# A fused attention and feed-forward kernel on eight cores: another prologue, with transposes of the first two units on TensorE and the scratch copy of the weights spread over three units

**Trace summary.** The page is one execution under the profiler, slowest core; times in us unless marked ns, Lnnn a source line. Parts: engine busy times, 40 slices in busy tenths (PEclk is TensorE's granted clock), DMA queues, the critical chain, the costliest instruction groups (busy, mean ns, idle before and its releaser), DMA issues.

```text
span 2406.2 us, 31057 instructions; the slowest of 8 cores (2391.6 to 2406.2 us)
## 1 busy us (share of the span) xinstructions
PE 2238.3 (93%) x10272; PEld 1008.1 (42%) x10272; DVE 988.6 (41%) x1697; ACT 632.1 (26%) x832; POOL 204.5 (8%) x564
## 2 busy tenths in 40 slices
PE   0367799999999999999999999999999999999998
PEld 0122344444444444444444444444444444444443
DVE  1513325344352534445353534436254443525212
ACT  0021132322323232322313232231323223232211
POOL 1001110101000010101001010100101010010100
PEclk9779999999999999999999999999999999999999
DMA  9169935345543535346453544444554444434240
GB/s 213 23 113 206 211 110 175 105 150 159 147 145 109 177 104 166 107 148 171 129 173 97 169 110 157 126 132 163 132 179 111 152 119 146 147 108 147 88 158 35
DMA packets 218701, 331.86 MB, mean 138 GB/s; under 512 B 144688, under 2 KB 144688, under 8 KB 218544
## 3 DMA queue, kind: packets, MB, share of 16 engines
q1 hardware_dynamic: 73728, 268.47, 33.5%
q10 hardware_dynamic: 135600, 34.14, 8.0%
q0 software_dynamic: 9216, 27.27, 7.0%
HBM read 277.39 MB, written 46.14 MB: 134 GB/s over the span
## 4 chain that ended last, share of the span: by engine, by line
PE 90%; DMA 6%; ACTq 2%; DVE 1%; ACT 1%; issue 1%; POOL 0%; SPq 0%; DVEq 0%; POOLq 0%
PE pf L400 28%; PE pf L382 26%; PE pf L386 26%; PE pa L319 7%; DMA gu<-wgu 3%; PE pa L359 2%; ACTq L619 2%; DMA scr_gu<-gu 1%; DMA xT<-xh 1%; DMA x<-x 1%; ACT xh L612 0%; DVE bn L449 0%; PE pa L347 0%; DVE bn L450 0%; ACTq L631 0%
## 5 line engine op out<-in xcount | busy, mean ns | idle before, releaser
L382 PE MATMUL pf<-xT,gu 128*128 128x512 bf16 x3072 | 732.8, 382 | 73.9 <-DMA xT<-xh 36.3
L386 PE MATMUL pf<-xT,gu 128*128 128x512 bf16 x3072 | 729.1, 380 | 0.0
L400 PE MATMUL pf<-wd_sb,h 128*128 128x512 bf16 x3072 | 665.6, 379 | 0.0
L521 DVE TENSOR_TENSOR h<-silu,pf 128x512 bf16<-128x512 bf16 x384 | 264.0, 688 | 829.9 <-PE pf L386 667.1
L658 ACT ACTIVATE silu<-pf 128x512 bf16<-128x512 f32 x384 | 228.9, 596 | 990.5 <-PE pf L382 967.9
L382 PEld LDWEIGHTS pf<-xT,gu 128*128 128x128 bf16 x3072 | 300.6, 98 | 443.9 <-issue 87.9
L386 PEld LDWEIGHTS pf<-xT,gu 128*128 128x128 bf16 x3072 | 301.8, 98 | 366.6 <-issue 7.1
L400 PEld LDWEIGHTS pf<-wd_sb,h 128*128 128x128 bf16 x3072 | 300.7, 98 | 362.3
L319 PE MATMUL pa<-xT,wqkv_sb 128*128 128x512 bf16 x768 | 178.9, 388 | 75.5 <-DMA xT<-xh 75.5
L531 DVE TENSOR_TENSOR x<-y,x 128x1024 f32<-128x1024 f32 x64 | 78.3, 1224 | 306.2 <-ACT y L671 306.2
L234 POOL TENSOR_SCALAR stats<-stats 128x1 f32<-128x1 f32 (+1 forms) x112 | 25.6, 228 | 2007.3 <-DVE stats L452 2006.1
(11 more groups left out here) (38 smaller groups left out, 617.0 us busy)
## 6 DMA issues: line engine op xcount, KB each, us to landing
gu<-scr_gu SPq DMA_DIRECT2D x360, 512.0 KB, 3.8
x<-x SPq DMA_DIRECT2D x64, 512.0 KB, 5.0
out<-x SPq DMA_DIRECT2D x64, 512.0 KB, 2.6
gu<-wgu POOLq DMA_DIRECT2D x24, 512.0 KB, 15.9
scr_gu<-gu SPq DMA_DIRECT2D x24, 512.0 KB, 9.6
wqkv_sb<-wqkv POOLq DMA_DIRECT2D x12, 512.0 KB, 8.6
wd_sb<-wd POOLq DMA_DIRECT2D x24, 256.0 KB, 18.8
wo_sb<-wo POOLq DMA_DIRECT2D x4, 512.0 KB, 12.0
```

The lines of the kernel that those rows point to most:

```text
L382: ins = eng.matmul(g[:], gu[:, o:o + 128], half(xT3, kc), start=(kc == 0), stop=(kc == KC - 1))
L386: ins = eng.matmul(u[:], gu[:, o:o + 128], half(xT3, kc), start=(kc == 0), stop=(kc == KC - 1))
L400: ins = eng.matmul(pf[m % 4][:], h[:, 512 * kc + 128 * j:512 * kc + 128 * j + 128], wd[:, D * kc + 512 * hf:D * kc + 512 * hf + 512], star ...
L521: eng.tensor_mul(half(h, k), half(silu, k % 2), pf[2 * (k % 2) + 1][:]).then_inc(v_h, 1)
```

**Old kernel.**

| what | before |
|---|---|
| median of 3 runs | 2403.53 us (2403.05 to 2849.6) |
| the profiled execution: its time, and the span of its slowest core | 2407.82 us, 2406.2 us |
| spans of the 8 cores | 2391.6 to 2406.2 us |
| PE busy | 2238.3 us (93%) |
| DVE, ACT, POOL busy | 988.6, 632.1, 204.5 us |
| PE busy per 20 us, from 0 to 160 us | 0, 0, 0, 11.50, 8.32, 0, 7.48, 8.69 |
| the same from 160 to 300 us | 20.00, 17.71, 10.70, 13.67, 12.88, 14.46, 17.24 |
| DMA share per 20 us, from 0 to 160 us | 0.87, 1.03, 1.08, 0.46, 0.00, 0.00, 0.55, 0.97 |
| the same from 160 to 300 us | 0.49, 1.02, 1.03, 1.04, 1.04, 1.03, 0.68 |
| PE from 300 to 420 us | busy all 120 us, granted clock 1.00, DMA share 0.39 to 0.52 |
| PE, longest waits | 75.5 us for transposes ahead of projections, 36.3 us for them ahead of gate/up, 32.5 us for int32 weight loads |

**Task.**

```python
# x: (32, 2048, 1024) float32; layernorm without learned weights
def attn(x):
    Q, K, V = x @ Wq + bq, x @ Wk + bk, x @ Wv + bv       # 1024 x 1024
    # segments of 512 rows; head h (64 wide) takes rows h % 4, h % 4 + 4, ... of its segment
    scores = sum_over_head_dim(Qs * Ks) * 64 ** -0.5       # one score per row and head
    probs = softmax(scores, over the 128 rows of the segment)
    out[...] = probs * Vs                                  # zero at all other (row, head) pairs
    return out @ Wo + bo
def ffn(x):                                                # weights int32, times 1/127
    return (silu(x @ wg.T) * (x @ wu.T)) @ wd.T            # 1024 -> 3072 -> 1024
x = x + layernorm(attn(layernorm(x)))
x = x + layernorm(ffn(layernorm(x)))
```

**Modification.** Unit 0 and unit 1 transpose their normalized rows by TensorE, with an identity matrix, into PSUM (`pe_turn`), and ScalarE copies them out (`turn_evict`); DMA transposes begin with unit 2's. The small statistics of unit 0 are worked out row tile by row tile rather than by four. The down weights are loaded before chunk 4 of unit 0 (20 of 24), and the bias `bo` after the transposes. The scratch tensor is filled in thirds: chunks 16 to 23 are written in unit 0, 8 to 15 in unit 1, 0 to 7 in unit 2; what isn't yet in it is read again as int32 with a cast, so that unit 1 loads 16 casting chunks and unit 2 loads 8. Unit 1's projections stand ahead of unit 0's first chunk, in other PSUM banks, and its further attention four chunks earlier.

```diff
@@ -136,6 +146,27 @@
         g_l3 = sem("gl3")
         g_l4 = sem("gl4")
+        def cast(n):
+            return n % HCN < HCN - 8 * (n // HCN)
+        def keeps(n):
+            return cast(n) and n % HCN >= HCN - 8 * (n // HCN + 1)
+        def turn(a, third, j):
...
         def xT_cols(t, j):
             return t[:].rearrange("p (c s) -> p c s", s=512)[:, :, 128 * j:128 * j + 128]
+        def landed(n):
+            return sum(1 for m in range(n % RING, n + 1, RING) if cast(m) == cast(n))
+        def stores(n):
+            return sum(1 for m in range(n % RING, n + 1, RING) if keeps(m))
         def xh_slot(j):
             return xh[:, D * j:D * j + D]
...
-                    s = k % RING
+                    eng.wait_ge(d_st[s], 16 * stores(n))
                     eng.dma_start(out=gu[:, 2 * D * s:2 * D * s + 2 * D], in_=scr_gu[k]).then_inc(d_gu[s], 16)
+                def keep_gu(p, k):
+                    n = HCN * p + k
+                    s = n % RING
+                    eng.wait_ge(d_gi[s], 16 * landed(n))
+                    eng.dma_start(out=scr_gu[k], in_=gu[:, 2 * D * s:2 * D * s + 2 * D]).then_inc(d_st[s], 16)
                 for u in range(2):
                     for j in range(4):
                         load_x(u, j)
-                for k in range(HCN):
-                    s = k % RING
-                    eng.wait_ge(d_g0[s], 16 * (k // RING + 1))
-                    eng.dma_start(out=scr_gu[k], in_=gu[:, 2 * D * s:2 * D * s + 2 * D]).then_inc(d_st[s], 16)
-                    if 8 <= k < 12 and units > 2:
-                        load_x(2, k - 8)
-                for s in range(RING):
-                    eng.wait_ge(d_st[s], 16 * (HCN // RING))
+                for k in range(16, HCN):
+                    if k == 20 and units > 2:
+                        for j in range(4):
+                            load_x(2, j)
+                    keep_gu(0, k)
                 for p in range(units):
-                    if p + 1 < units:
-                        for k in range(RING):
-                            load_gu(p + 1, k)
-                    for j in range(3):
-                        store(p, j)
-                    if p + 1 < units:
-                        for k in range(RING, HCN):
-                            load_gu(p + 1, k)
-                            if k == 8:
-                                store(p, 3)
-                            if k in (10, 13, 16, 19) and p + 3 < units:
-                                if k == 10:
-                                    eng.wait_ge(d_o[p % 3], 64 * (p // 3 + 1))
-                                load_x(p + 3, (k - 10) // 3)
-                store(units - 1, 3)
+                    for k in range(HCN):
+                        if p + 1 < units:
+                            if not cast(HCN * (p + 1) + k):
+                                load_gu(p + 1, k)
+                            if keeps(HCN * (p + 1) + k):
+                                keep_gu(p + 1, k)
+                        if k == 3:
+                            for j in range(3):
+                                store(p, j)
+                        if k == 8:
+                            store(p, 3)
+                        if k in (10, 13, 16, 19) and p + 3 < units:
+                            if k == 10:
+                                eng.wait_ge(d_o[p % 3], 64 * (p // 3 + 1))
+                            load_x(p + 3, (k - 10) // 3)
                 for s in range(3):
                     n = len([p for p in range(units) if p % 3 == s])
...
-                def load_gu0(k):
-                    s = k % RING
-                    if k >= RING:
-                        eng.wait_ge(t_gu, k - RING + 1)
-                        eng.wait_ge(d_st[s], 16 * (k // RING))
-                    eng.dma_start(out=gu[:, 2 * D * s:2 * D * s + 2 * D], in_=wgu_d[k]).then_inc(d_g0[s], 16)
+                def load_gu(p, k):
+                    n = HCN * p + k
+                    s = n % RING
+                    if n >= RING:
+                        eng.wait_ge(t_gu, n - RING + 1)
+                        if stores(n - RING):
+                            eng.wait_ge(d_st[s], 16 * stores(n - RING))
+                    eng.dma_start(out=gu[:, 2 * D * s:2 * D * s + 2 * D], in_=wgu_d[k]).then_inc(d_gi[s], 16)
...
@@ -278,73 +328,114 @@
                 load_attn(0)
                 for k in range(RING):
-                    load_gu0(k)
-                for k in range(8):
-                    eng.dma_start(out=wd[:, D * k:D * k + D], in_=wd_d[k]).then_inc(d_wd, 16)
+                    load_gu(0, k)
                 eng.wait_ge(v_one, 1)
-                l1(0)
-                l2(0)
-                l3(0)
+                for j in range(4):
+                    l1(0, j, 1)
+                    load_wd(2 * j)
+                    load_wd(2 * j + 1)
                 if units > 1:
-                    l1(1)
+                    for j in range(4):
+                        l1(1, j, 1)
+                        for k in range(8 + 3 * j, 11 + 3 * j):
+                            load_wd(k)
+                l2(0, 0, 1)
+                l2(0, 1, 1)
+                l3(0, 0, 1)
+                l2(0, 2, 1)
+                l3(0, 1, 1)
+                l2(0, 3, 1)
+                l3(0, 2, 1)
+                l3(0, 3, 1)
+                for k in range(RING, HCN):
+                    load_gu(0, k)
+                    if k == 15 and units > 1:
+                        l2(1, 0, 4)
+                    if k in (14, 16, 18, 20):
+                        load_wd(13 + k // 2)
                 for p in range(units):
                     a = p + 1
-                    if p == 0:
-                        for k in range(RING, HCN):
-                            load_gu0(k)
-                            if k >= 8:
-                                eng.dma_start(out=wd[:, D * k:D * k + D], in_=wd_d[k]).then_inc(d_wd, 16)
-                            if k == 19 and a < units:
-                                l2(a)
-                    elif a < units:
-                        l2(a)
-                    if a < units:
-                        l3(a)
+                    more = a < units
+                    ints = [k for k in range(HCN) if more and cast(HCN * a + k)]
+                    if p and more:
+                        l2(a, 0, 4)
+                    for k in ints[:RING]:
+                        load_gu(a, k)
+                    if more:
+                        l3(a, 0, 4)
                     if a % 4 == 3 and a + 1 < units:
                         eng.wait_ge(t_w, 8 * a + 8)
                         eng.wait_ge(t_gu, HCN * (p + 1))
                         load_attn((a + 1) // 4)
                     l4(p, 0)
                     if p + 2 < units:
-                        l1(p + 2)
+                        l1(p + 2, 0, 4)
                     l4(p, 1)
                     l4(p, 2)
                     l4(p, 3)
+                    for k in ints[RING:]:
+                        load_gu(a, k)
             @block.tensor
             def _(eng):
+                def pe_turn(a, third, j):
+                    i = turn(a, third, j)
+                    if third:
+                        eng.wait_ge(a_x3, 4 * a + j + 1)
+                    else:
+                        eng.wait_ge(a_x1, 4 * a + j + 1)
+                    if i < 12:
+                        if i >= 2:
+                            eng.wait_ge(a_cp, i - 1)
+                        dst = pt[i % 2]
+                    else:
+                        eng.wait_ge(v_w, 16)
+                        dst = pt[2 + j]
+                    for c in range(KC):
+                        ins = eng.transpose(dst[:, 128 * c:128 * c + 128], xh_slot(j)[:, 128 * c:128 * c + 128], ident[:])
+                    ins.then_inc(t_t, 1)
...
                     g, u = pf[2 * (k % 2)], pf[2 * (k % 2) + 1]
-                    if p == 0:
-                        eng.wait_ge(d_g0[s], 16 * (k // RING + 1))
-                    else:
-                        eng.wait_ge(d_gu[s], 16 * ((n - HCN) // RING + 1))
+                    eng.wait_ge((d_gi if cast(n) else d_gu)[s], 16 * landed(n))
                     if k == 0:
-                        for j in range(4):
-                            eng.wait_ge(d_t[j], 32 * p + 32)
+                        if p < 2:
+                            eng.wait_ge(a_cp, 4 * p + 12)
+                        else:
+                            for j in range(4):
+                                eng.wait_ge(d_t[j], 32 * (p - 2) + 32)
+                        if p == 0:
+                            eng.wait_ge(a_v, 2 * min(units, 2))
...
@@ -403,37 +496,55 @@
                     ins.then_inc(t_d, 1)
                 eng.wait_ge(d_c, 48)
+                for j in range(4):
+                    pe_turn(0, 0, j)
                 proj_q(0, 0)
                 proj_k(0, 0)
-                proj_v(0, 0)
                 proj_q(0, 1)
```

(217 more changed lines are left out.)

58 lines of the change are left out of this document (34 added, 24 removed).

**Outcome.** Change in run time: -3.2%.

The kernel takes 2327.36 us, median of 4 runs (2324.59 to 2327.89), against 2404.41 us for the kernel before (4 runs): ratio 0.9679, 95% interval 0.966 to 0.9698, so 3.2% or 77 us faster. The profiled execution took 2324.59 us; its cores span 2317.4 to 2323.0 us, where those of before spanned 2391.6 to 2406.2 us.

The account below looks back on a forecast made before the run. It took TensorE to set the time from about 290 us on, so all gain comes from the starved prologue before: 2403 - 80 (unit 0's earlier down groups) + 17 (paid by units 1 and 2) = 2340 us, range 2312 to 2370.

Parts of the forecast that it names:

- an earlier start without DMA transposes: Prologue: with TensorE transposes, projections start at 32 to 35 us, not 68.50, and unit 0's chunks near 100 us, not 142.
- a shorter first stage: Unit 0's chunks: about 110 us, so its down groups start near 210 us instead of 289.99.
- a price in unit 1: Unit 1's chunks: 16 casting loads, eight with a write, 4.8 us of DMA against 3.46 of matmuls, about 14 us lost.
- The projections start at 32 to 35 us instead of 68.5: Prologue: TensorE transposes, with the rows' small loads landed at about 21 us, bring the first projection forward by 36 us.
- the second unit's row loads then hold VectorE for some 5 us: Prologue, after the projections start: this wait leaves about 30 of the 36 us gained.
- From there to the first chunk about 12 us less: Unit 0's attention to first chunk: row tiles and no DMA transposes save about 12 us; copies and early projections take some back.
- the DMA transpose of 16.94 us: Placed between unit 0's attention and its first chunk; dropping it was part of the 12 us saving there.
- Unit 0's chunks take 110 us: Unit 0's chunk stage: 14 us for the first four, about 4 each for chunks 4 to 15, about 6 each for 16 to 23.
- about 6 each for the eight with a write: Unit 0's chunks 16 to 23: they need both casting load and scratch write, about 6 us each.
- Units 1 and 2 pay 14 and 3 us: Later chunk stages: casting loads and writes moved there cost unit 1 about 14 us and unit 2 about 3 us.
- The way to a slower kernel: Casting chunks keep 7.1 us by load latency; units 1 and 2 lose 73 us: 2434 us. Slower by over 2%: chance 0.02.

**Why the prediction was right, and where its terms were off.**

**The main cause.** The kernel is 77 us faster (2404.41 to 2327.36 us), and half of that goes with the transposes of the first two units on TensorE: with DMA transposes put back alone the kernel took 2365.61 us, 38 us more. In the first 60 us the DMA engines are full with weight loads; before, one transpose alone held ScalarE's queue for 23.17 us, and the first projection came at 68.5 us on the slowest core. With TensorE it comes at 28.2 us, and the first chunk 44 us earlier (88.3 against 132.3 us, medians of the cores). With DMA transposes alone put back it comes at 129.0 us, 41 us later. In that run the same DMA transpose took 43.0 us at most and 3.1 us at least. Part of the 41 us may be due to the early down weights, for in that run the first projection comes 10 us later than before the change (79.6 against 69.7 us), with the DMA engines full for longer; a kernel with DMA transposes and late down weights was not run.

The Trainium skill, "Advanced Engine Details and Errata", section X-Bar Transpose (TRN2), says that transposing DMAs are as fast as regular ones. No run here times a plain transfer beside a transpose of the same size; what the runs show is that one transpose lands in 3.1 us after the weight loads and in 24.2 to 43.0 us among them. The Trainium skill's page "VectorE: DVE Perf Modes", in the rules for kernel authors, advises TensorE for a 128x128 transpose whose result may lie in PSUM; the trace agrees: eight of them, one row tile, take 0.61 to 1.01 us here and ScalarE's copy out of PSUM 1.02 us.

**The second cause** is DMA work taken out of unit 0's chunks. They took 148.5 us before and 101.5 us after. With the down weights put back among the chunk loads alone the kernel took 2342.47 us, 15 us more; with the whole scratch copy in unit 0 as well, 2352.15 us, 25 us more. But with the scratch copy alone put back it took 2329.49 us, not to be told from the changed kernel. Unit 0's chunks then took 117.2 us, 15.7 us more, and unit 1's 97.1 us and not 106.9, so 9.8 us came back. The thirds move a cost; the early down weights remove one, loaded while the DMA engines had nothing to do (share 0.00 from 80 to 120 us before, and 0.00 from 60 to 80 us with the down weights late, where the changed kernel has 0.79).

The transposes, and the down weights and scratch copy together, put back separately, sum to 38 + 25 = 63 us, if they may be added. Some 14 us are left for the early projections of unit 1, the new order and the row-tile statistics. With down weights and scratch copy both put back, unit 0's chunks took 138.6 us, 10 us less than before; the 48 projection matmuls that left this stage are worth 10.4 us. That is an argument and no test: with these projections woven into the chunks again the kernel took about 2345 us, but that edit also kept GpSimd from issuing loads for 15 us.

**The steps of the prediction.** It forecast 2340 us, range 2312 to 2370, and 2327 us lies in it. The mechanisms held: an earlier start without DMA transposes, a shorter first stage, a price in unit 1. Several sizes did not hold, and one agreement is partly luck.

- *The projections start at 32 to 35 us instead of 68.5, and the second unit's row loads then hold VectorE for some 5 us, so that about 30 us remain.* The projections started at 27.8 us (69.7 us before, medians), 42 us earlier and not 36. PE then waited 6.2 us for VectorE's product, which stood behind those loads. The wait was right, the start was forecast 4 to 7 us too late.
- *From there to the first chunk about 12 us less, some of it given back; the first chunk near 100 us, not 142.* From the first projection to the first chunk it took 61 us instead of 64 (medians of the cores' own lengths), with the wait of 6.2 us and unit 1's projections inside. The saving at the first chunk was forecast as 42 us and measured as 44 us. But nearly all of it was the earlier start, where the prediction had 30 us from the start and 12 us from this stretch: two errors cancelled. Both ends of that saving were forecast about 10 us too late: the first chunk came at 88.3 us, and before the change at 132.3 us. One step had a row in the wrong place: the DMA transpose of 16.94 us begins at 140.70 us and is unit 1's. Before the change the first chunk's matmuls ran ahead of it, after 36.27 us of waiting for unit 0's, and it held the projections of unit 1:

```profile
132.52 3.57 PE L382 MATMUL pf<-xT,gu 128*128 128x512 bf16 x8 [36.27 <-DMA xT<-xh]
...
157.89 6.26 PE L319 MATMUL pa<-xT,wqkv_sb 128*128 128x512 bf16 x16 [7.04 <-DMA xT<-xh]
```

  In the changed kernel ScalarE's copies were the last link: it applies, TensorE turns, ScalarE copies, 3.5 us a row tile:

```profile
75.97 1.23 ACT L752 ACTIVATE xh<-x,stats 128x1024 bf16<-128x1024 f32 x1
78.56 1.02 ACT L763 ACTIVATE xT<-pt 128x1024 bf16<-128x1024 bf16 x1 [1.36 <-PE pt L395]
79.48 1.23 ACT L752 ACTIVATE xh<-x,stats 128x1024 bf16<-128x1024 f32 x1
82.07 1.02 ACT L763 ACTIVATE xT<-pt 128x1024 bf16<-128x1024 bf16 x1 [1.36 <-PE pt L395]
```

- *Unit 0's chunks take 110 us: 14 for the first four, about 4 each for chunks 4 to 15, about 6 each for the eight with a write.* They took 101.5 us. On the slowest core the first four took 16.1 us. Chunks 4 to 15 took 3.7 us each, or 3.45 us without the output projections between them, which is the matmuls' own 2 x 1.73 us. The last eight took 4.9 us each: this term, forecast at 6 us, is the largest error, some 9 us. The 4.9 us are near the bandwidth estimate for load and write, 3.2 + 1.6 = 4.8 us, but only on average: the first two of the eight still ran at 3.5 us, and the ring's turns of four below take 21.6 to 22.7 us, so 5.4 to 5.7 us a chunk. The chain of waits in the changed kernel shows this stage, the only one of unit 0 where load and write still alternate:

```profile
146.30 1.74 PE pf L479 x8
148.57 13.42 DMA gu<-wgu
162.05 9.28 DMA scr_gu<-gu
171.86 11.81 DMA gu<-wgu
183.73 9.78 DMA scr_gu<-gu
```

- *Units 1 and 2 pay 14 and 3 us.* Unit 1 paid 9.8 us, unit 2 nothing (97.1 us before and after). The reason held for unit 1: with its writes moved to later units its chunks took 97.1 us, and the loss appeared in unit 2 (108.2 us), which then had 16 casting loads and eight writes. Unit 2 paid nothing in the changed kernel because its first four pairs of load and write ran under unit 1's down groups. Left out of the sum were 1.8 us for transposes between unit 0's down groups.
- *The way to a slower kernel, every casting chunk at 7.1 us because latency sets the ring.* It fell: without writes a casting chunk costs no more than its matmuls, in unit 0 as in unit 1. The 7.1 us go with writes and down weights in the same stage: with both put back, unit 0's chunks took 138.6 us again, against 101.5 us.

Summed: forecast 42 + 38 - 17 = 63 us, measured 44 + 47 - 12 = 79 us by the cores' medians. The forecast was 13 us too slow, nearly all of it in unit 0's chunks and in what units 1 and 2 pay.

**What to carry to other kernels.**

At the head of a kernel, where every weight is still to be loaded, keep small transfers that something waits for off the DMA engines, even if the same transfer is cheap later; an idle TensorE can turn a row tile there in 1 us, plus 1 us of ScalarE for the copy. Ask of every load in a DMA-bound stage whether an earlier stretch had the engines idle: bytes moved there were a gain here (15 us), bytes moved to a later busy stage were mostly a loan (15.7 us won, 9.8 us paid back). An engine that issues loads in order must have nothing ahead of them that waits for something late.

**What the runs showed of the hardware.**

With the DMA transposes put back, one DMA transpose of a 128x1024 bf16 tile landed in 3.1 us after the weight loads and in 43.0 us among them, and its issue alone held ScalarE's queue for up to 26.00 us. In chunks 4 to 15 of unit 0 of the changed kernel, on its slowest core, casting loads of 0.52 MB in a ring of four kept pace with matmuls of 3.46 us per chunk, with no wait of TensorE for them. They had taken 15.9 us in the median to land before; the median over all in the changed kernel is 9.2 us.
